# Score banks in twos: exponentials and row maxima of 1024 columns in a graph and attention kernel

### Which function is being tuned?

```python
def layer0(feats, adj):
    fp = feats @ fc_w.T + fc_b
    logits = (fp @ q_w.T + q_b) + swapaxes(fp @ k_w.T + k_b)
    masked = logits + (1.0 - adj) * NEG_INF
    masked = where(masked >= 0, masked, 0.01 * masked)
    return softmax(masked) @ fp + feats

def layer1(x, adj):
    q, k, v = (split_heads(x @ W.T + b) for W, b in ((Wq, bq), (Wk, bk), (Wv, bv)))
    logits = q @ k.T / sqrt(32) + log(clip(adj, 1e-8, None))[:, None]
    out = merge_heads(softmax(logits) @ v) @ Wo.T + bo
    return layer_norm(x + out, gamma, beta)
```

### What does the change do?

The four score banks are allocated as two tensors of 1024 columns, and `s_ps[r]` becomes a view of half of one. Each exponential and each row maximum of the second layer covers one such tensor, and counts two on its semaphore. The masks stay one for each bank of scores; each waits for the joined exponential that holds its quarter. On ScalarE, the exponentials of the second pair stood as three, then the copies of K and Q, then one; now one joined, the copies, one joined.

```diff
--- before.py
+++ after.py
@@ -135,7 +135,8 @@
         scaled, out_gamma = sb("scaled", S, D), sb("out_gamma", S, D)
         out_sb = [sb("out_sb0", S, D), sb("out_sb1", S, D)]
 
-        s_ps = [bank(f"s_ps{r}") for r in range(R)]
+        s_ps2 = [ctx.enter_context(nc.psum_tensor(f"s_ps{r}{r + 1}", [P, 1024], F32)) for r in range(0, R, 2)]
+        s_ps = [s_ps2[r // 2][:, (r % 2) * 512:(r % 2 + 1) * 512] for r in range(R)]
         f_ps = [bank("f_ps0"), bank("f_ps1")]
         o_ps, a_ps = bank("o_ps"), bank("a_ps")
 
@@ -603,11 +604,11 @@
                 bank = bank_of(f"V{p}", k)
                 has_drained(fn(V[:, S * p:S * (p + 1), :], bank[:, :], ACT.Copy), f"V{p}")
 
-            def exp_scores(k, p, r):
-
-                if r == 0:
+            def exp_scores(k, p, r2):
+
+                if r2 == 0:
                     act.wait_ge(sT_filled, nth(k, p) + 1)
-                fn(probs[:, r, :, :, :], s_ps[r][:, :], ACT.Exp).then_inc(exp_ready, 1)
+                fn(probs[:, 2 * r2:2 * r2 + 2, :, :, :], s_ps2[r2][:, :], ACT.Exp).then_inc(exp_ready, 2)
 
             def log_of_sums(k, p):
                 act.wait_ge(attended, nth(k, p) + 1)
@@ -632,13 +633,12 @@
                 if t.exists():
                     copy_k(t, 1)
                 if (t + -1).exists():
-                    for r in range(3):
-                        exp_scores(t + -1, 1, r)
+                    exp_scores(t + -1, 1, 0)
                 if t.exists():
                     copy_k(t, 0)
                     copy_q(t, 0)
                 if (t + -1).exists():
-                    exp_scores(t + -1, 1, 3)
+                    exp_scores(t + -1, 1, 1)
                 if (t + 1).exists():
                     exp_first_layer(t + 1, 0)
                     exp_first_layer(t + 1, 1)
@@ -662,8 +662,8 @@
                     upper_OT(t + -1, 1)
                 if t.exists():
                     copy_v(t, 1)
-                    for r in range(R):
-                        exp_scores(t, 0, r)
+                    exp_scores(t, 0, 0)
+                    exp_scores(t, 0, 1)
                 if (t + 1).exists():
                     upper_x1T(t + 1)
                 if (t + 2).exists():
@@ -776,11 +776,11 @@
                                                    fcb_col[:, c, :], xT_in[u.parity][:, c, :, :],
                                                    ALU.add, ALU.add), f"AG{c}")
 
-            def row_max(k, p, r):
+            def row_max(k, p, r2):
 
                 dve.wait_ge(s_filled, nth(k, p) + 1)
-                v.tensor_reduce(neg_max[:, r, :], s_ps[r][:, :].rearrange("p (j n) -> p j n", j=S * C), AX_X, ALU.max,
-                                negate=True).then_inc(max_ready, 1)
+                v.tensor_reduce(neg_max[:, 2 * r2:2 * r2 + 2, :], s_ps2[r2][:, :].rearrange("p (j n) -> p j n", j=2 * S * C), AX_X, ALU.max,
+                                negate=True).then_inc(max_ready, 2)
 
             def split_shifts(k, p):
 
@@ -810,7 +810,7 @@
             def mask_last(p, r):
                 if r == 1:
                     dve.wait_ge(clip_ready, T)
-                dve.wait_ge(exp_ready, R * (PAIRS * (T - 1) + p) + r + 1)
+                dve.wait_ge(exp_ready, R * (PAIRS * (T - 1) + p) + r + 1 + (r + 1) % 2)
                 v.tensor_tensor(probs[:, r, :, :, :], probs[:, r, :, :, :],
                                 adj_clip[:, S * p:S * (p + 1), :].unsqueeze(2).to_broadcast([P, S, C, N]),
                                 ALU.mult).then_inc(probs_ready, 1)
@@ -871,8 +871,8 @@
                 if (t + 1).exists():
                     invert_sum0(t + 1)
                 if t.exists():
-                    for r in range(R):
-                        row_max(t, 0, r)
+                    row_max(t, 0, 0)
+                    row_max(t, 0, 1)
                     split_shifts(t, 0)
                 if (t + -1).exists():
                     normalise(t + -1, 1)
@@ -894,12 +894,10 @@
                     scale_rows(t + -1, 1)
                 if t.exists():
                     row_max(t, 1, 0)
-                    row_max(t, 1, 1)
                 if (t + -1).exists() and not is_last(t):
                     scale_rows(t + -1, 1)
                 if t.exists():
-                    row_max(t, 1, 2)
-                    row_max(t, 1, 3)
+                    row_max(t, 1, 1)
                     split_shifts(t, 1)
 
             def lower_first(dst, src, hi_ready):
@@ -982,7 +980,7 @@
                     return
                 if r == 0:
                     pool.wait_ge(clip_ready, k.n + 1)
-                pool.wait_ge(exp_ready, R * nth(k, p) + r + 1)
+                pool.wait_ge(exp_ready, R * nth(k, p) + 2 * (r // 2) + 2)
                 g_.tensor_tensor(probs[:, r, :, :, :], probs[:, r, :, :, :],
                                  adj_clip[:, S * p:S * (p + 1), :].unsqueeze(2).to_broadcast([P, S, C, N]),
                                  ALU.mult).then_inc(probs_ready, 1)
```

### Where does the old version spend its time?

The page is one execution under the profiler, slowest core; times in us unless marked ns, Lnnn a source line. Parts: engine busy times, 40 slices in busy tenths (PEclk is TensorE's granted clock), DMA queues, the critical chain, the costliest instruction groups (busy, mean ns, idle before and its releaser), DMA issues.

```text
span 940.4 us, 30849 instructions
## 1 busy us (share of the span) xinstructions
PE 903.6 (96%) x12628; PEld 797.1 (85%) x12628; DVE 701.1 (75%) x1397; ACT 601.4 (64%) x1321; POOL 692.3 (74%) x546
## 2 busy tenths in 40 slices
PE   6799999999999999999999999999999999999884
PEld 5688898888889888889888888988888888888773
DVE  3467877877777787877787787778777778777665
ACT  4466676666666666667666666667666766666552
POOL 1267787777787787778778778778777877877753
PEclk9799999999999999999999999999999999999997
DMA  4011112212201221210221220122121022211001
GB/s 168 23 47 57 47 35 69 68 58 68 67 26 58 69 69 57 69 51 30 69 69 58 68 68 25 57 68 69 58 68 55 27 69 68 64 63 36 28 31 35
DMA packets 33369, 53.86 MB, mean 57 GB/s; under 512 B 2928, under 2 KB 20848, under 8 KB 33264
## 3 DMA queue, kind: packets, MB, share of 16 engines
q1 hardware_dynamic: 33264, 52.19, 17.3%
HBM read 35.40 MB, written 16.78 MB: 55 GB/s over the span
## 4 chain that ended last, share of the span: by engine, by line
PE 94%; DVE 3%; ACT 1%; issue 1%; DMA 0%; POOL 0%; SPq 0%; DVEq 0%; ACTq 0%
PE f_ps L325 40%; PE a_ps L471 9%; PE s_ps L404 7%; PE o_ps L444 7%; PE f_ps L370 6%; PE s_ps L423 6%; PE a_ps L447 6%; PE a_ps L464 3%; PE s_ps L417 3%; PE f_ps L361 2%; PE f_ps L354 2%; PE s_ps L410 1%; DVE neg_max L782 1%; DVE probs L814 1%; ACT probs L610 0%
## 5 line engine op out<-in xcount | busy, mean ns | idle before, releaser
L986 POOL TENSOR_TENSOR probs<-probs,adj_clip 128x512 f32<-128x512 f32 x252 | 338.6, 1376 | 176.3 <-ACT probs L610 176.3
L782 DVE TENSOR_REDUCE neg_max<-s_ps 128x4 f32<-128x512 f32 x256 | 160.7, 681 | 25.1 <-PE s_ps L404 25.1
L610 ACT ACTIVATE probs<-s_ps 128x512 f32<-128x512 f32 x256 | 136.3, 605 | 43.5 <-PE s_ps L423 43.5
L444 PE MATMUL o_ps<-probs,V 128*32 128x128 f32 x2048 | 105.5, 277 | 6.0 <-DVE probs L814 3.1
L447 PE MATMUL a_ps<-probs,ones 128*32 128x128 f32 x2048 | 103.9, 274 | 0.0
L775 DVE SCALAR_TENSOR_TENSOR x1T<-f_ps,cols,xT_in 128x512 f32<-128x512 f32 x64 | 47.7, 745 | 67.9 <-PE f_ps L370 67.9
L591 ACT ACTIVATE OT_hi<-OT 128x512 fp32r<-128x512 f32 x64 | 40.4, 632 | 86.9 <-DVE OT L802 86.9
L1002 POOL TENSOR_TENSOR out_gamma<-scaled,rows 128x512 f32<-128x512 f32 x63 | 82.0, 1301 | 10.5 <-POOL out_sb L1008 3.1
L807 DVE TENSOR_TENSOR OT_lo<-OT,OT_hi 128x512 fp32r<-128x512 f32 x64 | 69.2, 1082 | 23.1 <-ACT OT_hi L591 23.0
L964 POOL TENSOR_TENSOR xT_lo<-xT_in,xT_hi 128x512 fp32r<-128x512 f32 x62 | 78.1, 1281 | 5.9 <-ACT xT_hi L561 5.9
L325 PE MATMUL f_ps<-fcw_hi,xT_hi 128*128 128x258 f32 x256 | 78.5, 307 | 3.7 <-DVE fcw_lo L931 2.0
(11 more groups left out here) (124 smaller groups left out, 2628.5 us busy)
## 6 DMA issues: line engine op xcount, KB each, us to landing
xT_in<-in_xT SPq DMA_DIRECT2D x32, 512.0 KB, 4.6
out<-out_sb SPq DMA_DIRECT2D x63, 256.0 KB, 2.2
adj_in<-in_adj SPq DMA_DIRECT2D x32, 256.0 KB, 3.1
adjT_in<-in_adjT SPq DMA_DIRECT2D x32, 256.0 KB, 2.9
w_in<-in_wT SPq DMA_DIRECT2D x1, 1024.0 KB, 8.7
fcw_nat<-in_fc_w SPq DMA_DIRECT2D x1, 256.0 KB, 3.1
fcw_in<-in_fc_wT SPq DMA_DIRECT2D x1, 256.0 KB, 4.1
rows<-in_row_vectors SPq DMA_DIRECT2D x1, 256.0 KB, 9.1
```

What stands on the lines that cost most here:

```text
L444: mm(o_ps[r * DK:(r + 1) * DK, n], V[:, S * p + s, f0:f0 + DK], probs[:, r, s, o, :], start=True, stop=True)
L610: fn(probs[:, r, :, :, :], s_ps[r][:, :], ACT.Exp).then_inc(exp_ready, 1)
L782: v.tensor_reduce(neg_max[:, r, :], s_ps[r][:, :].rearrange("p (j n) -> p j n", j=S * C), AX_X, ALU.max, negate=True).then_inc(max_ready, 1)
L986: g_.tensor_tensor(probs[:, r, :, :, :], probs[:, r, :, :, :], adj_clip[:, S * p:S * (p + 1), :].unsqueeze(2).to_broadcast([P, S, C, N]), ...
```

### How fast was the old version?

| | before |
|---|---|
| time, median of 3 runs | 942.09 us (942.01 to 942.11) |
| profiled execution: its own time / its span | 942.18 us / 940.4 us |
| PE, busy | 903.6 us, 96% |
| VectorE (DVE), busy | 701.1 us, 75% |
| GpSimd (POOL), busy | 692.3 us, 74% |
| ScalarE (ACT), busy | 601.4 us, 64% |
| masks on GpSimd, L986 | 252, 338.6 us |
| row maxima, L782 | 256, 160.7 us, mean 681 ns |
| exponentials, L610 | 256, 136.3 us, mean 605 ns |

### What happened to the run time?

The kernel now needs 1.4% more time.

| | before | after |
|---|---|---|
| time, median | 942.1 us (942.01 to 942.2) | 955.11 us (953.58 to 955.58) |
| ratio, 95% interval | | 1.0138 (1.0122 to 1.0154) |
| profiled execution, span | 940.4 us | 953.7 us |
| VectorE busy / ScalarE busy | 701.1 / 601.4 us | 673.3 / 596.4 us |

The kernel is 13 us slower (955.1 - 942.1). ScalarE and VectorE are busy for less time than before, so what they saved didn't reach the end, and something else was added. It is not TensorE's clock: its mean granted share was 0.985 in both profiled executions. These are lines of the page of the kernel after: the chain that ended last (to compare with the earlier trace rows), and two of the costliest groups, with their counts, busy time and mean.

A forecast was written before the change was run, and what follows sets the result against it. The prediction took TensorE (PE) to bound the kernel. At the program's end, -0.4 us of maxima and about +0.3 us of masks gave 942.09 - 0.1 = 942.0 us, between 940.9 and 943.4.

The forecast's parts named there:

- The loop bound by PE with nothing else near it: Steady loop: time saved on ScalarE, VectorE or GpSimd is idle time; only a new wait or first and last groups matter.
- The delay of the mask, 0.45 us: First mask on GpSimd: waiting for 1024 columns in place of 512 starts it about 0.45 us later.
- The loop hides it: Steady loop: masks had 1.04 us to spare before the attention matmuls; some 0.6 us are left, so the delay costs nothing.
- Nothing gained by the joins: ScalarE: four exponentials in a row take 2.07 us, two of 1024 columns would take 2.1 us, so no gain.
- The end of the program: Last groups, where PE waits for shifts and masks: -0.4 us from the maxima and about +0.3 us from the masks.
- The way to a slower end that was named: VectorE's traffic slows masks; attention matmuls begin 0.1 us late in most of 64 pairs, 5 us in all, 947 us.
- the 0.6 us: Time some masks on GpSimd would still have to spare, of 1.04 us, before the attention matmuls that read them.

### Why was the prediction wrong?

It forecast 942.0 us, between 940.9 and 943.4, with no difference as the likeliest outcome; the kernel took 955.1 us, ratio 1.0138 (1.0122 to 1.0154).

**The main cause.** The first mask of each iteration on GpSimd waits for an exponential of 1024 columns in place of 512 and starts 0.42 us later. Seven instructions of GpSimd follow with no gap that takes up the delay, and are late with it, to the end of the last of them, `apply_gamma` (it multiplies the scaled rows of the layer norm by gamma). While that one runs, `q_eff`, a VectorE instruction of 4 columns that the first layer's logits need, is held: its median went from 386 to 1115 ns. The logits come late, with them the bank that PE needs for the projection of K, and PE waits for it 30 times, 11.9 us, and for the copy of K, which ScalarE makes late for the same reason, 29 times, 5.2 us. With nothing joined and only that first mask made to wait for two exponentials, the kernel took 954.2 us. With the whole change and `apply_gamma` made to wait until `q_eff` is done, it took 929.7 us.

**The loop bound by PE with nothing else near it: wrong, and the first step that failed.** The prediction took from a chain 94% PE, and from waits of PE that were listed twice at most, that only a new wait could move the end. The waits of the weight loads in the same trace, which it didn't use, had two entries that name a releaser and were met once in an iteration: for the shifts, 30 times and 9.8 us, and for the copy of K, 30 times and 8.5 us. PE was "busy" 903.6 us in the kernel before (942.2 us). With nothing joined and GpSimd made to wait for `q_eff` and for `shifts`, the other small VectorE instruction that it holds (16 columns, the shifts of the second score product), PE was busy 892.3 us and the kernel took 931.1 us, with the same 12,628 matmuls, the same exponentials and masks, and nearly the same mean granted clock (0.985 and 0.987). So most of the 11.3 us between them was waiting that PE's row doesn't show as gaps. The Trainium skill, page Trainium Kernel Development and Optimization, section Best Practices, says to judge the distance to the limit by MFU (the share of the peak arithmetic rate that is reached) and by how busy the weight loads are, not the matmuls. The runs agree: the share of the weight loads was 85% before, 83% after and 86% with those waits placed, while the matmuls' showed 96, 95 and 96%.

**The delay of the mask, 0.45 us: right in size** (0.42 us measured).

**"The loop hides it": the step that made the error of 13 us.** The prediction compared the delay with the 1.04 us that the second pair's masks had ahead of the matmuls that read them. That was true of those masks: with the second pair's exponentials alone joined, the kernel took 943.2 us, ratio 1.0006 (0.9991 to 1.0021). The first pair's masks had as much to spare at their reader: before, they end at 498.59 (493.58 + 5.01) and the attention matmuls begin at 499.85. But they have a queue behind them, and the end of that queue had no time to spare. With the first pair's alone joined it took 954.1 us. The spans put the loss at (953.7 - 940.4) / 30 = 0.44 us an iteration, which is the delay within 0.02 us.

**Nothing gained by the joins: right.** Two exponentials of 1024 columns take 1.94 us where four of 512 took 2.07 (forecast: 2.1, nothing less). The maxima take 0.12 us less for each of the 64 pairs (7.5 us in all; forecast were 0.15 to 0.2), and with them alone joined the kernel took 942.2 us, ratio 0.9995 (0.9981 to 1.0010).

**The end of the program: the sum right, by luck.** PE's waits there for the shifts fell by 1.1 us and those for the masks rose by 1.1 us; forecast were -0.4 for the maxima and +0.3 for the masks, and two terms some three times as large cancel. Nor did the maxima shorten the wait for the shifts, as the forecast has it: with them alone joined it was still 2.2 us, and with nothing joined and only the first mask later it was 1.3 us.

**The way to a slower end that was named** (masks using up the 0.6 us, the attention matmuls late, 947 us) was another one: the attention matmuls wait for masks only twice in the kernel after.

What was expected of the changed kernel with `apply_gamma` behind `q_eff` (941 to 943.5 us) rested on the same mistake as the prediction: 942 us was taken for the floor. The 929.7 us that it took show that 942 us was none.

### What carries over to other kernels?

When an instruction starts later, follow the delay down its own engine's queue until a gap takes it up, not only to the reader of its result: here the slack at the reader was 1 us and that at the end of the queue, seven instructions on, nearly none. Where TensorE depends on a small VectorE instruction of the kind that GpSimd holds, a long GpSimd instruction that has time to spare can be made to wait for it: two such waits were worth 11 us here in the kernel before, and one was worth 25 us (955.1 - 929.7) in the one after. Before a loop is called bound by PE, the weight loads' waits belong beside PE's, above all those that are met once in an iteration.

### What did the runs show of the hardware?

A VectorE instruction of 4 columns (`q_eff`) took 0.22 us with GpSimd idle and up to 1.24 us with GpSimd busy; one of 16 columns (`shifts`, the difference of two tiles) took 0.17 us when it wasn't held and up to 1.32 us when it was, and in the cases shown each ended within 0.03 us of the GpSimd instruction. The reduction of 16 columns just ahead of it (L789) took 0.17 us throughout, GpSimd busy or not. Which of two neighbours of GpSimd is met turned on a few tenths of a microsecond: before, `shifts` came 0.03 us after `add_beta` had begun and was held for all of it; after, it came 0.49 us ahead of `add_beta` and was held only by the end of `x1T_lo`. So the later queue shortened the hold of one small instruction (1.29 to 0.57 us) and lengthened that of the other (0.41 to 1.11 us).

The exponential of 1024 columns over two banks takes 1.02 us (mean), less than two of 512 at 0.605 us (mean) each. Back to back the difference is small: two of 1024 columns took 1.94 us, four of 512 took 2.07 us.
